# Decoder layer on one core: expert rows summed in four rounds from three more DRAM sections, and fifteen slot numbers changed

**Profile.** How to read it: one execution, slowest core, us unless ns; L and a number is a source line. 1 busy time by engine, 2 the same in 40 slices (tenths; PEclk the granted TensorE clock), 3 DMA queues, 4 the chain that set the end, 5 groups by cost and what they waited for, 6 DMA issues and landing times.

```text
span 453.0 us, 5945 instructions
## 1 busy us (share of the span) xinstructions
PE 340.5 (75%) x1749; PEld 229.6 (51%) x1749; DVE 300.1 (66%) x908; ACT 254.3 (56%) x438; POOL 218.8 (48%) x237
## 2 busy tenths in 40 slices
PE   1447657598986998995989999870537999999560
PEld 1213333264654655653656767660327856868360
DVE  4689998968999799999387386468238202222156
ACT  1857336977779798786465575620205575554012
POOL 4435755475356455426336032724673636465523
PEclk9999956989998899998689999896557999999866
DMA  4879800000000000000000000110112322210153
GB/s 124 241 213 327 262 2 1 0 1 0 2 0 0 2 1 1 0 3 0 0 1 2 1 1 1 43 52 15 38 45 60 94 71 69 64 56 15 60 151 93
DMA packets 29474, 23.96 MB, mean 53 GB/s; under 512 B 5448, under 2 KB 23943, under 8 KB 29440
## 3 DMA queue, kind: packets, MB, share of 16 engines
q1 hardware_dynamic: 27048, 19.50, 15.2%
q0 software_dynamic: 2304, 4.04, 2.7%
q10 hardware_dynamic: 88, 0.03, 0.0%
HBM read 13.73 MB, written 10.52 MB: 54 GB/s over the span
## 4 chain that ended last, share of the span: by engine, by line
PE 53%; DVE 17%; ACT 13%; issue 7%; POOL 4%; DMA 3%; DVEq 1%; SPq 0%; POOLq 0%; ACTq 0%
PE bank L1515 10%; PE bank L1506 9%; PE bank L1749 6%; PE bank L1737 6%; PE bank L1497 4%; ACT a L1280 3%; DVE bank L575 3%; POOL slots_in L1157 2%; DVE acc L679 2%; PE bank L1708 2%; PE bank L1596 2%; PE bank L1697 1%; ACT hid L1301 1%; DVE hc L623 1%; DVE stats L434 1%
## 5 line engine op out<-in xcount | busy, mean ns | idle before, releaser
L1169 POOL TENSOR_TENSOR yD<-yD,hc 128x512 f32<-128x512 f32 x64 | 83.1, 1298 | 82.7 <-DVE hc L623 76.1
L1506 PE MATMUL bank<-yD,w 128*128 128x512 f32 x128 | 71.2, 640 | 10.3 <-ACT hid L1301 10.3
L588 DVE TENSOR_TENSOR_SCAN h<-a,bank 128x512 f32<-128x512 f32 x64 | 77.8, 1215 | 1.5 <-ACT a L1280 1.1
L1515 PE MATMUL bank<-w,hid 128*128 128x128 f32 x512 | 72.4, 287 | 1.0 <-DVE acc L679 1.0
L1515 PEld LDWEIGHTS bank<-w,hid 128*128 128x128 f32 x512 | 66.0, 199 | 12.3 <-issue 9.0
L1497 PE MATMUL bank<-rows,selid 99*128 99x512 bf16 x128 | 51.4, 464 | 16.8 <-DVE hc L623 8.5
L1301 ACT ACTIVATE hid<-bank,cols 128x512 f32<-128x512 f32 x64 | 43.1, 684 | 26.0 <-PE bank L1506 15.8
L575 DVE TENSOR_TENSOR bank<-bank,u 128x512 f32<-128x512 f32 x64 | 43.6, 681 | 19.4 <-PE bank L1497 19.4
L1234 POOL DMA_INDIRECT y_rows<-yslot,dest x40 | 39.1, 977 | 31.6 <-DVE yslot L963 21.3
L1127 POOL TENSOR_TENSOR rstd<-vpe,nhalf 128x4 f32<-128x4 f32 (+1 forms) x19 | 20.9, 1098 | 56.7 <-DVE nmr L444 43.8
L1497 PEld LDWEIGHTS bank<-rows,selid 99*128 99x128 bf16 x128 | 14.0, 110 | 61.6 <-DVE hc L623 22.8
(11 more groups left out here) (236 smaller groups left out, 573.2 us busy)
## 6 DMA issues: line engine op xcount, KB each, us to landing
slots_in<-yslot SPq DMA_DIRECT2D x10, 258.0 KB, 5.7
xe_tok<-slots_in SPq DMA_DIRECT2D x8, 258.0 KB, 3.0
y_rows<-yslot SPq DMA_DIRECT2D x8, 256.0 KB, 5.2
x_tok<-in_x_dram SPq DMA_DIRECT2D x4, 256.0 KB, 3.8
w<-in_L_attn_up_w_dram SPq DMA_DIRECT2D x1, 1024.0 KB
yD<-y_rows SPq DMA_DIRECT2D x4, 256.0 KB, 5.2
xT<-y_rows SPq DMA_DIRECT2D x4, 256.0 KB, 5.2
out_dram<-acc SPq DMA_DIRECT2D x4, 256.0 KB, 2.3
```

The lines of the kernel that those rows point to most:

```text
L588: ins = v.tensor_tensor_scan(state_of(k), decay_of(k).rearrange("p j n -> p (j n)"), drive_of(k), 0.0, ALU.mult, ALU.add)
L1169: pool.tensor_tensor(grp(yD, g), grp(yD, g), read_of(k), ALU.add).then_inc(summed, 1)
L1506: pe.matmul(bank[UP_BANKS[f % 2]][:, 0:width(g)], w1[:, e, f * P:(f + 1) * P], grp(yD, g), start=True, stop=True).then_inc(up_ps, 1)
L1515: ins = pe.matmul(bank[DOWN_BANK][:, j * P:(j + 1) * P], hid[:, m % 2, f, j * P:(j + 1) * P], w2[:, e, f, :], start=(f == 0), stop=(f == F ...
```

**Old kernel.**

| what | value |
|---|---|
| median of 3 runs | 455.79 us (453.95 to 459.5) |
| the profiled execution | 454.75 us, of which its span is 453.0 us |
| TensorE busy | 340.5 us (75%) |
| VectorE busy | 300.1 us (66%) |
| ScalarE busy | 254.3 us (56%) |
| GpSimd busy | 218.8 us (48%) |
| mean granted TensorE clock | 0.886 of 2.4 GHz |

**Computes.**

```python
x = x + ssm_moe(_layernorm(x), ...)            # 16-state scan over each sequence, then top-1 of 4 experts
x = x + xattn(_layernorm(x), ctx, ctx, ...)    # one head, keys and values from ctx
x = x + ffn(_layernorm(x), ...)                # top-2 of 8 experts, below
```

```python
scores = softmax(x @ wg); gates, idx = top_k(scores, 2); gates /= max(sum(gates), EPS)
loc = position of the choice in its expert's queue; keep = loc < C; gates *= keep
disp = rows of x placed at (expert, loc)                       # 8 x 640 x 128
h = silu(disp @ fc1_w.T + fc1_b);  y = h @ fc2_w + fc2_b        # per expert, 128 -> 512 -> 128
res = x + gates[0] * y[first choice] + gates[1] * y[second choice]
out = layernorm(res) * ln_gamma + ln_beta
```

**Change tried.**

1. The y rows go to two tensors. Early slots and the late slots of experts 0 to 4 go to `y_rows` as before. The late slots of experts 5, 6 and 7 go to `y_more`, three sections of 2048 rows, one per expert; in each a token has one row whichever choice it was. `y_more` is zeroed in the prologue by 12 more DMAs.
2. A token's number of partition changes: a quad's 512 tokens lie four to a partition in DRAM, so each read takes one 2048-byte piece per partition in place of four of 512.
3. SP waits only for the scatters of expert 4 before it reads `y_rows`, then for those of expert 5, 6 and 7 before it reads each section of `y_more`.
4. DVE adds `y_rows` for all 16 tiles, both choices (32 instructions), between and behind the copies of experts 6 and 7, and then expert 5's section (16). PE adds expert 6's section by diagonals, then `acc` by four identity matmuls, then expert 7's section. All four quads are summed in PSUM.
5. ACT writes 32 diagonals (experts 6 and 7) in place of 24; DVE makes `g_more`, a token's gate for each of the three experts.
6. Fifteen slot numbers change. Those that the prediction speaks of: attention step 1 of group 1 on ACT 54 to 55, mixture step 3 of group 1 on ACT 34 to 36, mixture step 8 of group 2 on PE 57 to 56, attention step 4 of group 3 on DVE 88 to 89, one second choice 95 to 93, `EARLY_SLOT` 102 to 101.

```diff
-     "ACT": {1: 34, 2: 34, 3: 35, 4: 36, 6: 38, 7: 39, 11: 43},
+     "ACT": {1: 34, 2: 34, 3: 35, 4: 36, 6: 38, 7: 39, 11: 42},
...
-EARLY_SLOT = 102
+EARLY_SLOT = 101
...
+            for r in range(2):
+                do(v.tensor_tensor(loc[:, r, :, 0:MORE], oh[:, r, :, EM:E2],
+                                   g2[:, :, r:r + 1].to_broadcast([P, TILES, MORE]), ALU.mult))
+            v.wait_ge(dve_done, n[0])
+            link(v.tensor_tensor(g_more[:], loc[:, 0, :, 0:MORE], loc[:, 1, :, 0:MORE], ALU.add))
...
             for e in range(E2 + 1):
                 if e < E2:
                     destinations(e)
+                if e == EM + 2:
+                    v.wait_ge(acc_done, G)
+                    add_pair(0, 0)
+                    add_pair(0, 1)
                 if e:
                     for t in range(LT * (e - 1), LT * e):
                         take_out(t)
+                        if e > EM + 1:
+                            j = t - LT * (EM + 1)
+                            q, h = 1 + j // 4, j % 4
+                            add_pair(q, h // 2, range(2 * (h % 2), 2 * (h % 2) + 2))
...
+            for r in range(2):
+                add_pair(PG - 1, r)
...
+            for q in range(PG):
+                v.wait_ge(ld_more[0][q], 16)
+                v.wait_ge(dve_done, at["sum", q])
+                add_rows(q, more(0, q), g_more[:, :, 0])
...
-                sp.wait_ge(y_sent[k], 16 * GT * (QN // 2))
+                sp.wait_ge(y_sent[k], 16 * GT * (1 + (EM + 1 - k) // 2))
...
+            for r in range(MORE):
+                e = EM + r
+                sp.wait_ge(y_sent[e % 2], 16 * GT * (e // 2 + 2))
+                for g in range(PG):
+                    first = r * TOKENS + g * GW
+                    sp.dma_start(more(r, g), y_more[first:first + GW, :].rearrange("(p j) d -> p j d", j=GT)
+                                 ).then_inc(ld_more[r][g], 16)
...
+            for q in range(PG):
+                add_diagonal(q, 1)
+            for q in range(PG):
+                pe.wait_ge(dve_done, at["sum", q])
                 pe.matmul(bank[q][:], ident[:], acc[:, quads(q), :].rearrange("p j d -> p (j d)"),
-                          start=True, stop=False)
...
+                          start=False, stop=False)
+            for q in range(PG):
+                add_diagonal(q, 2).then_inc(sum_ps, 1)
```

More of the change, by code:

```diff
@@ L41 @@
 ROW = P + 1
+MORE = 3
+EM = E2 - MORE
+DIAG = 2
 NOWHERE = 0x7F000000
@@ L91 @@
     {"DVE": {1: 34, 4: 37},
-     "ACT": {3: 34, 6: 39, 8: 41},
+     "ACT": {3: 36, 6: 39, 8: 41},
      "PE": {0: 33, 6: 39, 7: 40, 8: 41}},
@@ L300, in decoder_layer @@
         den = sb("den", [P, TILES])
+        g_more = sb("g_more", [P, TILES, MORE])
         oh = sb("oh", [P, 2, TILES, 8])
@@ L363, in decoder_layer @@
         ld_y = [sem(f"ld_y{q}") for q in range(PG)]
+        ld_more = [[sem(f"ld_more{r}_{q}") for q in range(PG)] for r in range(MORE)]
         diag_done, sum_ps, stored = sem("diag_done"), sem("sum_ps"), sem("stored")
@@ L406, in read_of, with more @@
             return hc[:, k % HC_RING, 0:width(k // NS)]
+        def more(r, q):
+            if r < 2:
+                return tiles3(quad((delta, u)[r], q))
+            return am[:] if q == PG - 1 else tiles3((z0, z1, z2)[q][:])
         def tiles3(t):
@@ L950, in destinations @@
                 v.wait_ge(dve_done, n[0])
[L951 to L952 removed]
+                if e < EM:
+                    link(v.tensor_scalar(second[:, 0:LT], slot_no[:], firsts[:, e:e + 1], float(TOKENS),
+                                         ALU.is_ge, ALU.mult))
+                else:
+                    link(v.tensor_scalar(second[:, 0:LT], slot_no[:], 0.0, float((e - EM) * TOKENS),
+                                         ALU.mult, ALU.add))
                 link(v.tensor_tensor(dest[:, e, 1:CT], xe_tok[:, e % 2, :, P].bitcast(I32), second[:, 0:LT],
@@ L965, in take_out, with add_rows, add_pair @@
                 at["yslot", t] = n[0]
+            def add_rows(q, t, w, tiles=range(GT)):
+                for j in tiles:
+                    i = q * GT + j
+                    do(v.scalar_tensor_tensor(acc[:, i, :], t[:, j, :], w[:, i:i + 1], acc[:, i, :],
+                                              ALU.mult, ALU.add))
+                at["sum", q] = n[0]
+            def add_pair(q, r, tiles=range(GT)):
+                if r == 0:
+                    v.wait_ge(ld_y[q], 32)
+                else:
+                    v.wait_ge(dve_done, at["sum", q])
+                add_rows(q, (first_y, second_y)[r][:, quads(q), :], g2[:, :, r], tiles)
             for e in range(E2 + 1):
@@ L990, in finish @@
                 at["out", q] = n[0]
[L992 to L1000, removed]
+            for q in range(3):
+                sum_stats(q)
             finish(0)
@@ L1047, in _ @@
                 load(slots_in[q * GW:(q + 1) * GW, :].rearrange("(p r) d -> p r d", p=P), blank, zeroed)
+            for q in range(MORE * PG):
+                load(y_more[q * GW:(q + 1) * GW, :].rearrange("(p r) d -> p r d", p=P), blank[:, :, 0:P], zeroed)
             for q in range(2 * PG):
@@ L1230, in _, with send @@
                     dispatch(1, i)
-            def send(half, j, to):
-                pool.indirect_dma_start(y_rows[:], bass.IndirectOffsetOnAxis(ap=to, axis=0),
-                                        yslot[:, half, j * P:(j + 1) * P], None, bounds_check=2 * TOKENS - 1,
+            def send(half, j, to, rows_of=y_rows):
+                pool.indirect_dma_start(rows_of[:], bass.IndirectOffsetOnAxis(ap=to, axis=0),
+                                        yslot[:, half, j * P:(j + 1) * P], None, bounds_check=rows_of.shape[0] - 1,
                                         oob_is_err=False).then_inc(y_sent[half], 16)
@@ L1247, in _ @@
                     pool.wait_ge(dve_done, at["yslot", e * LT + j])
-                    send(e % 2, j, dest[:, e, 1 + j:2 + j])
+                    send(e % 2, j, dest[:, e, 1 + j:2 + j], y_rows if e < EM else y_more)
             for q in range(PG):
@@ L1425, in spread_gates @@
                     act.wait_ge(dve_done, at["gates"])
-                for k in range(2 * GT + 3 * e, 2 * GT + 3 * (e + 1)):
-                    act.activation(by_gate[:, k, :], ident[:], ACT.Copy, scale=g2[:, k // 2, k % 2:k % 2 + 1]
+                for k in range(DIAG * 2 * e, DIAG * 2 * (e + 1)):
+                    r, i = divmod(k, TILES)
+                    act.activation(by_gate[:, k, :], ident[:], ACT.Copy, scale=g_more[:, i, r + 1:r + 2]
                                    ).then_inc(diag_done, 1)
@@ L1448, in _ @@
                     i = q * GT + j
-                    src = bank[q][:, j * P:(j + 1) * P] if q else acc[:, i, :]
-                    ins = act.activation(acc[:, i, :], src, ACT.Identity, bias=nmr[:, i:i + 1], scale=rstd[:, i:i + 1])
+                    ins = act.activation(acc[:, i, :], bank[q][:, j * P:(j + 1) * P], ACT.Identity, bias=nmr[:, i:i + 1], scale=rstd[:, i:i + 1])
                 ins.then_inc(normed[4], 1)
```

53 lines of the change are left out of this document (25 added, 28 removed).

**Forecast.** PE was taken as the bound from 228 us, a latency chain from 304, packed PE from 344, a send-read-sum-norm chain from 422. -5.9 + 1.9 - 1.7 = -5.7 us from 454.75 gives 449.0 us; range 442 to 458.

**Effect.** The kernel now needs 1.5% less time.

Over 20 executions each, the changed kernel takes 449.91 us (446.94 to 456.15) and the kernel before 457.26 us (453.02 to 462.0). The ratio is 0.985, 95% interval 0.981 to 0.988: 1.5% faster, inside the 2% of "no change". The forecast was 449.0 us. The profiled execution takes 447.66 us, span 445.9. Some executions of most of these programs take over 1.5% longer than the fastest of the same program: ratios leave them out, and since the profiles of e1, e6 and e11 fell on such ones, I use of these three only stages in which other profiles of the same code agree, or that hold the edit alone. The forecast of the whole came true through errors that cancel.

A forecast was written before the change was run, and what follows sets the result against it.

The forecast's parts named there:

- Term 1: Scan and experts, around 209 to 230 us: `xrow` in ACT's wait -4.3, mixture step one slot up -1.6; -5.9 us.
- rival A: The clock holds: slow places at 213 us and in the end run at 2.4 GHz; 442.8 us, chance 0.25.
- Other slots at nothing: The other changed slots before 304 us, including two table loads removed from ACT, were costed at nothing.
- Term 2: Group 3's chain and last keys, from 304 us: later query norm and counts delay the first late expert; +1.9 us.
- Term 3: The end, from 422 us: reads and sums begin earlier, PE and the norm take most back; -1.7 us.
- B (the slots give nothing): Scan: ACT's order changes, but `gT` or DVE's scans hold PE just as long; 455.0 us, chance 0.2.
- C (the clock is lost): PE's idle time moves before the first late expert and into the end, slow stretch at 213 us stays; 460.3 us, chance 0.15.

The follow-up runs named there:

- e1: The kernel before with all the changed slot numbers and its old end; 451.79 us against 454.72, ratio 0.988.
- e6: The changed kernel with reads of expert 5's rows held back until expert 6's rows have landed; 451.98 us, kernel before 456.29 beside it.
- e11: The kernel before with only PE's slot of mixture step 8 of group 2 changed (57 to 56); ratio 0.996.
- e5: The kernel before with only ACT's slot of attention step 1 of group 1 changed (54 to 55); ratio 0.990.
- e3: The kernel before with two slots changed: ACT's attention step 1 of group 1 and PE's mixture step 8 of group 2; ratio 0.986.
- e10: The changed kernel with group 3's three numbers put back, PE's sums by quads, POOL instead of DVE finishing quads 0 and 1; 448.91 us, ratio 0.983.
- e4: The kernel before with DVE's attention step 4 of group 3, one second choice and EARLY_SLOT changed; 461.84 us, ratio 1.015.

**Why the prediction was right, and where its steps failed.**

**Term 1 (-5.9).** The mechanism was right in each step: `xrow` in ACT's wait, `gT` early, the 6.91 us gone, the 1.60 us at 230 us gone. By the ratios e5 has 4.7 and e11 1.7 us, where I had 4.3 and 1.6. In the two profiles the term is larger, 8.3 us of A and B (5.17 and 3.09), under its bound of -9.5 (whose three parts add up to 9.2). How it divides between the two numbers stays open. I took one short slow stretch in place of the long one, and one came, though only from 219 us on: the matmuls that DVE had waited 6.91 us for now stand ahead of it and run at 2.4 GHz. So the stage comes near to rival A's, and scan and experts end at 295.4 us, not 298. The size that was off is the mixture step's. Both waits of the forecast lie in A, so A's 5.17 us stand against the whole 5.9, and B's 3.09 against nothing: I counted the wait of 1.6 us and left the slow matmuls behind it to the bound, but with the wait went the stretch at 0.59.

**Other slots at nothing.** Right as far as tested: e3, with two numbers changed, has the A and B of the changed kernel (101.75 and 101.56 us). What the table loads alone are worth wasn't tried; they lie before 194.30 us, where a gain of their size would be hidden.

**Term 2 (+1.9).** The steps were right: query norm +2.3 (forecast 2.36), counts +2.1 (2.4). The last step was too large. The first read of rows landed in 2.71 us (about 3.0 before), and a bit more slack absorbed than I gave. Measured +1.2 to +1.5; PE's wait is 0.95 us, not 2, and the clock didn't fall for it (D is 60.49 us to the hundredth).

**Term 3 (-1.7).** Here the step on the reads and sends failed. Counted from PE's last down-projection, the first sum comes after 15.2 us; I had 13.0. Four sizes are in it. The send: I took 2.2 us to land and it took 4.41, +2.2. The first read 2.86 us until PE starts on it, in place of 3.1: -0.2. The 16 matmuls of expert 6 took 5.66 us, in place of 4.4, at a granted clock of 0.66 behind 5.2 us without work: +1.3. The four identity matmuls took 3.44 at full clock, in place of 5: -1.6. (The stated steps add up to 435.9 us, not to 435.3 as I wrote: the missing 0.6.) The norm was right: 12.77 us against 12.9. Over the profiles the new end as it stands takes 27.5 to 28.0 us (three of them) and the old one 27.4 to 29.0 (six): no gain that the profiles can tell.

The forecast named the contrary rule and took the other side. The Trainium skill ("DMA: Bandwidth & Descriptors", Latency and other measured facts) gives 2 us for an HBM access at high load, from which I had estimated sends up to 1.8 us later. e6 measures 2.05 us. In size the trace agrees with the page; that the memory is the place where they meet, no run here shows. My reason against it, a DMA share of 0.19, was an average over a stretch in which the new reads didn't yet exist. The late experts of the changed kernel have 0.33, and the end, where it matters, has 0.47:

```profile
414.80:430.00 15.20, 10.02 (x50) 8.14 (x51) 7.25 (x27) 0.00 (x0) 3.33 (x4) 0.78 0.47 158
```

And the trace of the kernel before did show it. I wrote that before the change no read ran beside a send, but the eight reads of `xe_tok` (258 KB) did, one at a time but for the first two. The landing times of the sends of the kernel before, all of them and then those from 402 us on, behind the last such read; third, the changed kernel's from 402.7 us on:

```profile
DMA to landing us min/median/max: 2.1/2.2/3.5
DMA to landing us min/median/max: 2.1/2.2/2.4
DMA to landing us min/median/max: 2.1/3.9/5.2
```

The send issued at 390.52 us, 0.04 us behind a read of `xe_tok`, took 3.35 us. I took my 2.2 us from sends that had no read beside them.

**Rivals.** B (the slots give nothing) is refuted by e3. A was right before 304 us and wrong at the end. C (the clock is lost) is refuted as a whole: the slow stretch went, and D didn't move. But in the end its condition was met, the rows of expert 6 landing 5.1 us behind the last down-projection, which is 427.4 us by the times of before; E lost 0.5 us there, not 1.9.

**What to carry to other kernels.**

Before work is overlapped with transfers, look at what the new transfers run beside: a small send on the critical path paid 2 us for large reads that nobody waited for yet. When several engines make one result in pieces, finish the first piece entirely before the others: here the order by quads was worth 3 us that the overlap alone didn't bring. Before an idle engine is given work at the end, look at what else waits for it to finish: POOL's last instruction moved the end of the program. And where totals scatter by more than the effect, compare stages between instructions that both kernels have.

**What the hardware did that I had not expected.**

The same instructions take different times at the start. These windows of the kernel before, and of e4, hold the same 242 matmuls from 60 us on, far ahead of e4's edits:

```profile
60.00:126.90 66.90, 55.47 (x242) 31.68 (x243) 58.70 (x104) 50.45 (x73) 32.80 (x30) 0.85 0.00 1
```
```profile
60.00:131.75 71.75, 59.27 (x242) 34.41 (x243) 58.71 (x104) 50.54 (x73) 32.82 (x30) 0.83 0.00 1
```

ACT, DVE and POOL are busy for the same time; PE's granted clock is lower and 4.8 us are lost. The stretch to 194.30 us took 193.9 to 199.3 us over the 13 profiles. All six executions of e4 took 461.3 to 462.4 us, so it isn't plain scatter between executions; what ties a program to one or the other I haven't found.

DVE slows down beside POOL where both work on tiles of this size (e10): 0.68 to 1.53 us for one DVE operation, 1.14 to 2.39 us for four others. The changed kernel itself shows it at 212.85 us, where one addition on DVE took 1.64 us beside one of 1.58 us on POOL, and another of DVE's form took 0.69.

The program doesn't end with its stores. In all 13 profiles POOL's closing record ends 5.97 us behind POOL's last instruction, and the span 0.2 us after that. In the kernel before, SyncE's own closing record ends 0.1 us ahead of POOL's, in the changed kernel 0.4 us, so the two are nearly level, and it goes unseen until POOL is given later work (e10).
